# Scores of the first batch row by f32 matmuls on 32-row tiles, in place of bf16 slots

**Trace summary.** How to read it: one execution, slowest core, us unless ns; L and a number is a source line. 1 busy time by engine, 2 the same in 40 slices (tenths; PEclk the granted TensorE clock), 3 DMA queues, 4 the chain that set the end, 5 groups by cost and what they waited for, 6 DMA issues and landing times.

```text
span 321.2 us, 9466 instructions
## 1 busy us (share of the span) xinstructions
PE 263.0 (82%) x3925; PEld 167.7 (52%) x3966; DVE 201.4 (63%) x507; ACT 255.7 (80%) x164; POOL 165.9 (52%) x276
## 2 busy tenths in 40 slices
PE   7594778689789897799978998999897788887775
PEld 6272454346555564455645655666554455554453
DVE  2699687484835979568599477777624364805424
ACT  2331476479899999997999787977989999999970
POOL 5648205869892454562788859374302330055550
PEclk9987799969999999999999999999999999979998
DMA  7400013306200540443516400015200000000222
GB/s 255 157 4 3 1 22 18 70 15 122 43 2 0 85 87 6 88 89 67 92 18 88 88 2 2 2 37 90 48 2 3 2 2 2 2 2 3 108 80 78
DMA packets 38942, 15.13 MB, mean 47 GB/s; under 512 B 35506, under 2 KB 37620, under 8 KB 38900
## 3 DMA queue, kind: packets, MB, share of 16 engines
q1 hardware_dynamic: 37664, 13.51, 20.4%
q10 hardware_dynamic: 1236, 1.01, 1.0%
HBM read 3.24 MB, written 2.10 MB: 17 GB/s over the span
## 4 chain that ended last, share of the span: by engine, by line
ACT 37%; PE 32%; issue 15%; DVE 9%; DMA 5%; ACTq 1%; POOL 0%; DVEq 0%; POOLq 0%
ACT probs L663 22%; ACT probs L673 15%; PE oacc L757 6%; PE scores L718 4%; PE scores L726 4%; PE scores L730 4%; PE scores L733 4%; DMA xs<-x 2%; DMA qT<-combos 2%; PE bank L858 2%; PE bank L794 2%; DVE combos L1010 1%; PE bank L805 1%; PE bank L822 1%; PE bank L844 1%
## 5 line engine op out<-in xcount | busy, mean ns | idle before, releaser
L673 ACT ACTIVATE probs<-scores 128x2048 f32<-128x2048 f32 (+1 forms) x72 | 128.6, 1786 | 33.4 <-PE scores L733 22.1
L663 ACT ACTIVATE probs<-probs 128x2048 f32<-128x2048 f32 (+1 forms) x72 | 130.5, 1820 | 0.1
L718 PE MATMUL scores<-qT,kT 128*128 128x512 bf16 x183 | 50.2, 387 | 27.7 <-ACT probs L673 25.5
L757 PE MATMUL oacc<-probs,val 128*32 128x128 f32 x1792 | 62.1, 280 | 2.0 <-ACT probs L663 2.0
L757 PEld LDWEIGHTS oacc<-probs,val 128*32 128x32 f32 x1792 | 46.6, 111 | 22.5 <-issue 16.0
L718 PEld LDWEIGHTS scores<-qT,kT 128*128 128x128 bf16 x224 | 18.7, 99 | 47.5 <-ACT probs L673 31.8
L494 POOL TENSOR_TENSOR sq<-raw 128x640 f32<-128x640 f32 x6 | 8.0, 1333 | 40.7 <-DVE raw L1100 32.0
L1010 DVE COPY combos<-parts 128x768 bf16<-128x768 bf16 (+1 forms) x94 | 25.5, 332 | 0.0
L605 POOL TENSOR_TENSOR big<-chosen,delta 128x256 f32<-128x256 bf16 x16 | 9.3, 612 | 27.6 <-DVE delta L1267 27.6
L726 PE MATMUL scores<-causal_bf,idb 128*128 128x384 bf16 x64 | 13.8, 339 | 10.4 <-ACT probs L673 5.1
L580 POOL TENSOR_TENSOR big<-xn,chosen 128x1024 f32<-128x1024 f32 x4 | 8.2, 2038 | 22.4 <-DVE ysl L1201 12.5
(11 more groups left out here) (176 smaller groups left out, 501.8 us busy)
## 6 DMA issues: line engine op xcount, KB each, us to landing
xs<-x SPq DMA_DIRECT2D x3, 512.0 KB, 7.5
out<-xs SPq DMA_DIRECT2D x3, 512.0 KB, 2.7
val_low<-val SPq DMA_DIRECT2D x16, 32.0 KB, 1.8
out<-xs SPq DMA_DIRECT2D x4, 128.0 KB, 2.0
wproj_sb<-wproj SPq DMA_DIRECT2D x1, 384.0 KB, 4.1
xs<-x SPq DMA_DIRECT2D x1, 256.0 KB, 3.4
xs<-x ACTq DMA_DIRECT2D x1, 256.0 KB, 7.7
wo_sb<-wo ACTq DMA_DIRECT2D x1, 256.0 KB, 7.0
```

Source lines behind the costliest of these rows:

```text
L663: nc.scalar.activation(pr, pr, ACT.Exp, scale=SOFT_CAP).then_inc(exp_done, 1)
L673: nc.scalar.activation(used(probs[:, u % PRING], u), used(scores[:], u), ACT.Tanh, scale=SCORE_SCALE)\
L718: last = nc.tensor.matmul(scores[:, R * g:R * g + R, :], kT[:, kt, g, :], qT[:, s % QRING, R * g:R * g + R, :], start=True, stop=True)
L757: last = nc.tensor.matmul(acc, val[:, kt, g, :], probs[:, u % PRING, R * g + r, :], start=False, stop=(u == LAST[s]), skip_group_check=True)
```

**Old kernel.**

| what | us |
|---|---|
| median of three runs (lowest to highest) | 323.96 (320.84 to 328.59) |
| the profiled execution: its time | 323.21 |
| the profiled execution: its span | 321.2 |
| ScalarE (ACT) busy, share of the span | 255.7 (80%) |
| TensorE matmuls (PE) busy | 263.0 (82%) |
| VectorE (DVE) busy | 201.4 (63%) |
| GpSimd (POOL) busy | 165.9 (52%) |
| chain that ended last: ACT, PE, issue, DVE, DMA | 37%, 32%, 15%, 9%, 5% |

**Computes.**

```python
xn = _layernorm(x)
q = (xn @ Wq.T).reshape(b, t, H, D)              # H = 16, D = 16
k = (xn @ Wk.T).reshape(b, t, G, D)              # G = 4, each serves R = 4 query heads
v = (xn @ Wv.T).reshape(b, t, G, D)
q = _apply_rope(_rmsnorm(q, q_norm_w), cos, sin)
k = _apply_rope(_rmsnorm(k, k_norm_w), cos, sin)
att = einsum('bhqd,bhkd->bhqk', q, k) / sqrt(D)   # causal mask: -inf
att = softmax(50 * tanh(att / 50))
y = einsum('bhqk,bhkd->bhqd', att, v)
out = x + (y @ Wo.T + bo) + ffn(xn)
```

**Modification.** For the first batch row (tiles below `DIRECT` = 8), rope writes f32 heads to `spread`, one strip of 32 columns (16 used, 16 zeros) for each of the four groups; TensorE transposes five 128x128 f32 blocks a tile (four of queries, one of keys), and a unit's scores are four f32 matmuls, each on a 32-row strip, of which 16 rows hold data. The split into parts, the eight slots and the DMA transposes stay for the second row alone, where a unit's scores and, for the units in `SPLIT`, its tanh come in two halves. The order of all tasks in `PLAN` is new, and several loads move from ScalarE's queue to SyncE's.

```diff
-EAGER = (3, 4, 9, 39, 43, 44, 45, 46)
+HELD = 2
+DIRECT = 8
-REWARM = 20
+REWARM = 8
+EAGER = (0, 2, 3, 4, 5, 6, 8, 9, 36, 43)
+SPLIT = (35, 38, 39, 40, 41, 42, 44, 45, 48, 49, 50, 51, 52, 53, 56, 57, 62, 63, 64, 69)
-QRING = 6
+QRING = 4
 # PLAN, its first entries
-        ("rope_b", 0, 1), ("project", 2), ("rope_b", 1, 1), ("project", 3), ("rope_split", 0, 1), ("rope_a", 2, 2),
-        ("rope_c", 0, 1), ("rope_d", 0, 1), ("rope_split", 1, 1), ("cross", 0)],
-    0: [("rope_c", 1, 1), ("rope_d", 1, 1), ("norm_a", 4, 4), ("cross", 1), ("rope_b", 2, 1), ("rope_split", 2, 1),
-        ("rope_c", 2, 1)],
+        ("rope_a", 0, 2), ("causal",), ("project", 2), ("rope_n", 0, 2), ("rope_b", 0, 1), ("rope_b", 1, 1),
+        ("project", 3), ("rope_a", 2, 2), ("cross_k", 0, 1), ("cross", 0), ("cross_k", 1, 1)],
+    0: [("norm_a", 4, 4), ("rstd", 4, 4), ("norm_a", 8, 4), ("cross", 1), ("rstd", 8, 4)],
+    2: [("rope_b", 2, 1), ("rope_b", 3, 1), ("cross_k", 2, 2), ("cross", 2), ("norm_b", 4, 4)],
...
+        qT = sb("qT", [P, DIRECT, R, P])
+        kT = sb("kT", [P, DIRECT, P])
+        spread = combos[:].rearrange("p a h s d -> p (a h s d)").bitcast(f32)[:, 0:2 * (R + 1) * P]\
+            .rearrange("p (a r g d) -> p a r g d", a=2, r=R + 1, g=G)
...
 # SyncE
-                if t < CROSSED - 1:
+                if t < DIRECT:
                     continue
...
 # VectorE, rope_b
+                for i in range(n):
+                    t = t0 + i
+                    if t >= 2:
+                        dve.wait_ge(filled, use(("cross", t - 2)) + 1)
+                    V.tensor_tensor(spread[:, t % 2, 0:R, :, 0:D].rearrange("p r g d -> p g r d"),
+                                    rall[:, HG * i:HG * i + H].rearrange("p (g r) d -> p g r d", g=G),
+                                    ib[:, HG * i:HG * i + H].rearrange("p (g r) d -> p g r d", g=G), ALU.mult)
+                    V.tensor_tensor(spread[:, t % 2, R, :, 0:D], rall[:, HG * i + H:HG * i + HG],
+                                    ib[:, HG * i + H:HG * i + HG], ALU.mult).then_inc(rot_ready, 1)
...
 # TensorE, transposes of the first row ("cross_k" does the same for the keys)
+                    pe.wait_ge(rot_ready, t + 1)
+                    for r in range(R):
+                        last = nc.tensor.transpose(bank[:, P * r:P * r + P], spread[:, t % 2, r].rearrange("p g d -> p (g d)"), idn[:])
+                    last.then_inc(filled, 1)
...
 # TensorE, score(u, a): scores of unit u; a is the half, first row in one go at a = 1
+                if s < DIRECT:
+                    if a == 0:
+                        return
+                    if kb < s % TB:
+                        for g in range(G):
+                            last = nc.tensor.matmul(scores[:, R * g:R * g + R, :], kT[rows_of(g), kt], qT[rows_of(g), s],
+                                                    start=True, stop=True)
+                    else:
...
+                        crossed_in()
+                        for g in range(G):
+                            nc.tensor.matmul(hi[:, g], kT[rows_of(g), kt], qT[rows_of(g), s, :, HALF:P],
+                                             start=False, stop=False, skip_group_check=True)
+                        for k in range(2):
+                            for g in range(G):
+                                last = nc.tensor.matmul(lo[HALF * k:HALF * k + HALF, g], kT[rows_of(g), kt, 0:HALF],
+                                                        qT[rows_of(g), s, R // 2 * k:R // 2 * k + R // 2, 0:HALF],
+                                                        start=False, stop=True, skip_group_check=True)
...
 # TensorE, the loop over units
-                    score(u)
+                    score(u, 0)
+                    if u - 1 not in SPLIT:
+                        score(u, 1)
                 if u >= LAG:
                     value(u - LAG)
+                if u - 1 in SPLIT and u < NU:
+                    score(u, 1)
...
 # ScalarE
+                    if u in SPLIT:
+                        mid = pr.shape[1] // 2
+                        for a in range(2):
+                            act.wait_ge(scores_ready, 2 * u + a + 1)
+                            nc.scalar.activation(pr[:, mid * a:mid * a + mid], sc[:, mid * a:mid * a + mid], ACT.Tanh,
+                                                 scale=SCORE_SCALE).then_inc(tanh_done, 1)
+                    else:
+                        act.wait_ge(scores_ready, 2 * u + 2)
+                        nc.scalar.activation(pr, sc, ACT.Tanh, scale=SCORE_SCALE).then_inc(tanh_done, 2)
```

More of the change, by code:

```diff
@@ L54 @@
 QKW = (H + G) * D
+ROW = P // G
 PROJ = QKW + G * D
@@ L114 @@
[L114 to L120, removed]
@@ new lines @@
+    7: [("cross_k", 4, 2), ("cross", 4), ("norm_a", 12, 4), ("drain", 1), ("suffix", 0, 0)],
+    8: [("cross", 5), ("out_norm", 0), ("suffix", 0, 1), ("rope_a", 6, 2), ("splines",), ("out_turn", 0),
+        ("base_b", 0)],
+    9: [("base_a", 1)],
+    10: [("drain", 2)],
+    11: [("out_norm", 1), ("rope_b", 6, 2)],
+    12: [("base_a", 2), ("rstd", 12, 4), ("out_project", 0)],
+    13: [("cross_k", 6, 2), ("norm_b", 8, 4), ("cross", 6), ("cross", 7)],
+    14: [("out_turn", 1), ("base_b", 1), ("out_norm", 2), ("turn", 8, 2)],
@@ new lines @@
+    25: [("out_project", 3), ("project_a", 12)],
+    26: [("project", 12), ("rope_b", 10, 2), ("rope_split", 10, 2)],
+    28: [("project_a", 13), ("out_turn", 4)],
+    29: [("rope_c", 10, 2), ("drain", 5), ("project", 13), ("turn", 14, 2), ("ffn_a", 0)],
+    30: [("out_norm", 5), ("project_a", 14), ("project", 14), ("rope_a", 12, 2)],
+    31: [("rope_d", 10, 2), ("base_a", 3), ("out_project", 4), ("sums", 1)],
+    32: [("project_a", 15), ("ffn_turn", 0, 0), ("project", 15)],
+    33: [("rope_b", 12, 2), ("drain", 6), ("rope_a", 14, 2)],
@@ new lines @@
+    34: [("out_turn", 5)],
+    35: [("out_norm", 6)],
+    36: [("base_b", 3), ("out_project", 5), ("rope_split", 12, 2), ("out_turn", 6), ("ffn_turn", 0, 1)],
+    37: [("rope_c", 12, 2), ("out_project", 6), ("rope_d", 12, 2), ("suffix", 1, 0), ("drain", 7)],
+    38: [("drain", 8)],
+    39: [("ffn_key", 0)],
+    40: [("rope_b", 14, 2), ("ffn_ch", 0), ("ffn_a", 1), ("ffn_turn", 1, 0)],
+    41: [("out_norm", 7), ("ffn_a", 2), ("drain", 9), ("ffn_turn", 1, 1), ("ffn_prod", 0)],
+    42: [("ffn_gb", 0)],
@@ new lines @@
+    43: [("out_turn", 7), ("out_norm", 8), ("ffn_a", 3), ("rope_split", 14, 2), ("out_project", 7), ("ffn_key", 1)],
+    44: [("out_turn", 8), ("ffn_prod", 1), ("ffn_turn", 2, 0)],
+    45: [("out_norm", 9), ("ffn_ch", 1), ("rope_c", 14, 2)],
+    46: [("out_project", 8), ("out_turn", 9), ("ffn_turn", 2, 1), ("drain", 10), ("rope_d", 14, 2)],
+    47: [("ffn_gb", 1), ("ffn_key", 2), ("drain", 11)],
+    48: [("ffn_turn", 3, 0)],
+    49: [("ffn_turn", 3, 1), ("ffn_ch", 2)],
+    50: [("out_norm", 10), ("out_project", 9)],
@@ new lines @@
+    51: [("ffn_prod", 2), ("ffn_key", 3), ("ffn_gb", 2), ("ffn_cand", 0), ("ffn_low", 0)],
+    53: [("out_turn", 10), ("ffn_cand", 1), ("ffn_low", 1)],
+    54: [("out_norm", 11), ("out_project", 10)],
+    56: [("ffn_prod", 3), ("ffn_cand", 2), ("ffn_ch", 3), ("ffn_low", 2)],
+    57: [("ffn_gb", 3), ("drain", 12)],
+    58: [("ffn_cand", 3), ("out_turn", 11), ("suffix", 1, 1), ("out_project", 11)],
+    59: [("out_norm", 12)],
+    60: [("ffn_low", 3), ("extremes",)],
+    61: [("grid_a",), ("grid_b",)],
@@ L183 @@
+    62: [("grid_c",), ("drain", 13), ("pick", 3), ("pick_add", 3), ("pick", 0), ("pick_add", 0), ("drain", 14)],
+    65: [("out_turn", 12)],
+    67: [("out_project", 12), ("out_norm", 13)],
+    68: [("out_turn", 13), ("pick", 1)],
+    70: [("pick_add", 1), ("out_norm", 14), ("out_project", 13), ("pick", 2)],
+    73: [("drain", 15)],
+    74: [("out_turn", 14), ("out_norm", 15), ("out_project", 14), ("out_turn", 15), ("pick_add", 2),
+        ("out_project", 15)],
 }
 TASKS = [t for ts in PLAN.values() for t in ts]
-CROSS = [t for t in TASKS if t[0] == "cross"]
@@ L187 @@
-IN_PSUM = ("turn", "project", "suffix", "out_norm", "out_turn", "out_project", "ffn_turn", "ffn_key", "ffn_ch", "ffn_gb",
+CROSS_K = [t for t in TASKS if t[0] == "cross_k"]
+IN_PSUM = ("turn", "project", "cross", "cross_k", "suffix", "out_norm", "out_turn", "out_project", "ffn_turn", "ffn_key", "ffn_ch", "ffn_gb",
            "extremes", "grid_a", "pick")
-USES = [t for t in TASKS if t[0] in IN_PSUM and not (t[0] == "project" and t[1] < EARLY)]
+USES = [t for t in TASKS if t[0] in IN_PSUM and not (t[0] == "project" and t[1] < EARLY)
+        and not (t[0] == "cross_k" and t[1] < HELD)]
@@ L194, with on_act @@
 RAW = 4
+def on_act(task):
+    return task[0] == "turn" and task[1] < EARLY or task == ("cross", 0)
 PICKS = [t[1] for t in TASKS if t[0] == "pick"]
@@ L353, in build @@
         out_done = sem("out_done")
[L356 to L361, removed]
         use = USES.index
@@ L370, in projected, with unrotated, group, rows_of @@
```

(211 more changed lines are left out.)

185 lines of the change are left out of this document (51 added, 134 removed).

**Forecast.** ScalarE, doing tanh and exp one after another from the first tanh, was taken to set the end. Start, first row and second row summed as 324 - 8.5 - 7 - 0.5 = 308; it said 309 us, range 301 to 318.

**Outcome.** New time over old: 0.9607, so faster.

The changed kernel takes 309.78 us (median of four runs, 309.0 to 310.0) against 323.05 us for the kernel before, a ratio of 0.9607 with a 95% interval of 0.9545 to 0.9669: faster by about 4%. The profiled execution of it took 309.81 us with a span of 308.2 us.

A forecast was written before the change was run, and what follows sets the result against it.

The forecast's parts named there:

- The earlier start: From tile 1's normalised rope to the first tanh: split and slots go, five transposes stay; first tanh at about 25 us, 8 to 9 us saved.
- The strips run together: First-row scores: four f32 matmuls of 512 columns, estimated at 0.87 us each, run together and fit beneath the 1.8 us exp.
- The rival with the largest price: Row strips run one after another: 3.5 us a unit's scores, about 356 us in all; slower by over 2% had chance 0.05.
- Half of the idle in the first row, 7 us: First row: DMA-transpose waits and VectorE's splitting of eight tiles go; half of roughly 15 us ScalarE idle saved, 7 us.
- Zero to 2 us in the second row: Second row: halved tanhs start after half the scores, but twenty add an instruction's fixed cost; gain zero to 2 us.

**Why the total was right and two of its steps were not.**

(A unit is one query tile of 128 tokens against one key tile, 36 units a batch row, so unit 36 is the first of the second row; ScalarE does a tanh and an exp for each, one after another.)

The time came out as forecast: 309.78 us measured, 309 predicted. The main cause has two halves of nearly equal size: in the profiles the first tanh comes 7.6 us earlier, at 25.96 in place of 33.55 us, and the second batch row takes 8.0 us less, 128.4 in place of 136.3 us. The part of the first row in between loses 2.5 us. The forecast had the first of these, and was wrong on the other two by errors that cancelled; that the total fits is luck.

- **The earlier start: right.** It was put at 8 to 9 us, because the split into bf16 parts, the eight slots and fifteen of twenty transposes, which stood between the rope and the first scores, go. 7.6 us were measured. The normalised rope of tile 1 ends at the same time in both kernels (21.22 and 21.03 us); the path behind it shrank from 12.5 to 4.7 us. With the loads put back on their old queue the first tanh came at 27.26 us, still 6.3 us earlier than before, so the loads are a small part of the start; and the median of that kernel, 307.09 us, is not above the changed kernel's, so moving the loads shows no gain in the whole time. The missing 1 us is partly the clock: TensorE did the first scores at half clock (0.50 from 22 to 24 us). With more filler matmuls, in the two gaps ahead of these scores, the first tanh came at 24.63 us.

- **The strips run together: right.** The rival with the largest price was that the four f32 matmuls of a unit, each on its own 32 rows of TensorE's array, go one after another, for 3.5 us a unit. They took 1.12 us as a group at a granted clock of 1.00, and from unit 11 to unit 36 both kernels need the same 91.13 us: the scores stay beneath the exp. Estimated from the f32 matmul of 384 columns (0.65 us), four of 512 in sequence would take 3.47 us, so the strips gain a factor of 3.1. The Trainium skill, in "TensorE: Matmul & The Clock Gate", section "Measured speedup vs the span model", states a measured speedup of 3.07 for four row tiles of 32 rows and 512 columns; by that, this estimate agrees.

- **Half of the idle in the first row, 7 us: wrong.** The step was that the waits for DMA transposes and VectorE's splitting would go, and half of roughly 15 us of idle with them. (15 us is the idle from the first tanh to unit 11, 50.45 less 35.48; the whole row held 19.3.) The DMA wait went: at the diagonal of tile 3 (the unit of that query tile against its own keys) ScalarE waits 2.02 us in place of 5.78. But the stretch from the first tanh to unit 11 took 52.96 us in place of 50.45. TensorE's granted clock was 0.50 (1.2 GHz) from about 20 to 47 us. The change cuts the filler matmuls ahead of the first transposes from 20 to 8, and TensorE stood idle for 2.14 us up to 19.17 us and, with five transposes between, again for 2.28 us up to 22.21; the clock fell as these transposes ended. The two projections ahead of unit 4 then held its scores back, and ScalarE idled 7.28 us there (2.65 before), more than the DMA wait had cost. With more filler matmuls, which held the clock at 1.00 to about 29 us, the stretch took 48.23 us: the longer half clock had cost 4.7 us in that trace, the fastest of four executions. The clock is not the whole miss: at 0.93 with the fillers, against 0.91 before, the stretch was 2.2 us shorter and not 7. Other idle had come in for the DMA wait: still 4.13 us ahead of unit 4, and 2.27 and 2.21 us ahead of units 2 and 8, where the kernel before had none. There the new order runs the exp of units 0 and 6 ahead, so that no exp lies between two tanhs and ScalarE waits out the scores. The rest of the row had little to give: from unit 11 on ScalarE was already the limit, with 86.83 of 91.13 us busy before, and the 8.7 us that VectorE saved there bought nothing.

- **Zero to 2 us in the second row: wrong, it gave 8.0.** The step weighed halved tanhs by half of a wait against the fixed cost of an instruction, and gave the new order of the tasks no term. ScalarE's busy time in that row is the same in both kernels (125.32 and 125.31 us), and its idle fell from 11.0 to 3.05 us. With the tanhs whole again, in the new order, the row took 133.1 us, with 8.0 of idle and 125.10 busy, and the kernel 315.09. With the halves alone, in the old order, the row took 135.0 us, with 8.3 of idle and 126.71 busy, and the kernel 322.7, no different from before. So the halves are worth 4.7 us in the new order and 1.3 in the old one, where they also cost 1.4 us of busy time; the order, with all else of the change that reaches this row, is worth 3.2 us with whole tanhs. Neither is the cause by itself, and which moved task does it stays open. The forecast priced the order at nothing although 11 us of idle stood in that row's waits.

A sum that lands on the time proves none of its terms: here -7 and -0.5 were forecast for the two rows, and +2.5 and -8.0 came.

**What to carry to other kernels.**

Cut both traces at a few marks of the engine that sets the end (first start, a batch boundary, last end) before crediting a gain to a part of the change: the idle of the whole span fell by 3.7 us here while the stretches moved by -7.6, +2.5 and -8.0. When a chain of preparation is shortened, look at what kept TensorE busy in it: with fewer filler matmuls and transposes it stood idle twice for over 2 us before 22.21 us, its clock fell to half at about 20 us, and more fillers won back up to 4.7 us in the stretch to unit 11. When a wait is removed, look for the next one: ScalarE's idle moved here from the DMA wait to units 2, 4 and 8. What it gives to halve a producer's and a consumer's instruction depends on the other work: with the old order it gave 1.3 us, with the rest of the change 4.7; that the producer is freer for the second half there is a guess that no run tests.

**What the hardware did that was not expected.**

The half clock lasted long under load. From 22 to 46 us TensorE was busy for 20.03 of 24.00 us and its granted clock stayed at 0.50; it rose during the projections ahead of unit 4. With more filler matmuls ahead, the clock was 1.00 from 20 to 28 us, at half for about 7 us between 28 and 36 us, and 1.00 again from 36 to 40 us. At 0.50 the scores of a full unit took 2.13 us (start at 32.42 us) in place of 1.12 (at 49.05).

Splitting nineteen tanhs of the second row (the twentieth is unit 35, the last of the first) raised ScalarE's busy time there by little in the new order, 125.31 us against 125.10 with the tanhs whole, and by more in the old one, 126.71 against 125.32. One half of 1,024 columns took 1,043 ns in its record and a whole one of 2,048 took 1,889, but two halves in succession filled 1.96 to 2.01 us of the chain that ended last, from 240 us on (1.92 to 1.96 for a whole one): their records overlap.
